# Broadcast loads of the second batch placed behind three groups of weight loads, and the last tile's output made quarter by quarter

### What does this kernel compute?

```python
mod = (silu(c) @ wmod).reshape(16, 6, 1, 1024)
sa, ca, ga, sb, cb, gb = mod split on axis 1
ga, gb = sign(g) * max(|g|, 0.25)
h = layernorm(x) * (1 + ca) + sa
x = x + ga * (x1 + corrected @ W_le + b_le)
h = layernorm(x) * (1 + cb) + sb
static = gelu(h @ W1.T) @ W2.T
dyn = sum over the 8 best routes of (h . U_sel) * Z * V_sel * gamma
x = x + gb * (static + dyn)
```

### Which lines change?

The three broadcast loads that stood together in tile 6 ahead of the third group of W2 loads now stand behind the third group (`bcga`), behind the fourth (`bcsb`) and at the start of tile 7 (`bccb`); the fourth broadcast load (`bcgb`, tile 8) moves from ahead of the third group to behind it. In the last tile the last W2 group and the dynamic part are run per quarter of the output (128 tokens x 512 columns), after all four loads of the group; VectorE forms each quarter and SyncE's queue stores it.

```diff
@@ -196,7 +196,7 @@
...
-        "w1_mm gelu out_mm x3m_c x3_c"
+        "w1_mm gelu out_mm x3m_c x3_c last_mm last_c last_d"
...
@@ -221,13 +221,15 @@
                         w2_load(sp, 16 * t + l)
                 if w == 1 and 0 < t and t + 1 < NT:
                     h2_transpose(sp, t + 1)
-                if w == 1 and t == TPB - 2:
+                if w == 2 and t == TPB - 2:
                     sp.wait_ge(S["rows_d"], 32)
                     sp.wait_ge(S["rows_e"], 32)
                     bc_load(sp, 1, 0, "bcga_d")
+                if w == 3 and t == TPB - 2:
                     bc_load(sp, 1, 1, "bcsb_d")
+                if w == 0 and t == TPB - 1:
                     bc_load(sp, 1, 2, "bccb_d")
-                if w == 1 and t == TPB:
+                if w == 2 and t == TPB:
                     sp.wait_ge(S["x3_c"], 2 * TPB)
                     bc_load(sp, 1, 3, "bcgb_d")
                 if w == 3 and 0 < t and t + 2 < NT:
@@ -235,8 +237,14 @@
             if t + 1 < NT:
                 for l in range(4):
                     w2_load(sp, 16 * (t + 1) + l)
+        for q in range(4):
+            b, t0 = tok(NT - 1, q // 2)
+            cols = slice(512 * (q % 2), 512 * (q % 2) + 512)
+            sp.wait_ge(S["last_c"], q + 1)
+            sp.dma_start(out=oh[b, t0:t0 + 128, cols], in_=xs[:, slot(NT - 1, q // 2), cols]).then_inc(S["last_d"], 16)
         for s in range(6):
-            sp.wait_ge(S[f"x_out{s}"], 16 * ((2 * NT - s + 5) // 6))
+            sp.wait_ge(S[f"x_out{s}"], 16 * ((2 * NT - 2 - s + 5) // 6))
+        sp.wait_ge(S["last_d"], 64)
 
     def wmod_load(sp, i):
         if i >= 4:
@@ -319,7 +327,6 @@
             out_store(pool, t - 1)
             if t + 2 < NT:
                 x_load(pool, t + 2)
-        out_store(pool, NT - 1)
 
     def x_load(pool, t):
         for g in range(2):
@@ -381,8 +388,10 @@
             pe_w2(pe, t, 2)
             if nxt:
                 pe_route(pe, n, 1)
-            pe_w2(pe, t, 3)
-            pe_dyn(pe, t)
+                pe_w2(pe, t, 3)
+                pe_dyn(pe, t)
+            else:
+                pe_last(pe, t)
 
     def pe_first(pe):
         for p in range(4):
@@ -660,6 +669,21 @@
                                        start=(w == 0 and i == 0 and j == 0), stop=False)
             mm.then_inc(S["w2_free"], 1)
 
+    def pe_last(pe, t):
+        pe.wait_ge(S["gelu"], 16 * t + 16)
+        for i in range(4):
+            pe.wait_ge(S[f"w2_d{i}"], 16 * (4 * t))
+        for g in range(2):
+            pe.wait_ge(S[f"zt{g}"], 16 * t)
+            for h in range(2):
+                for i in range(8):
+                    pe.matmul(bout[g][h], hid[:, 1, i, 128 * g:128 * (g + 1)], w2r[:, i // 2, i % 2, 512 * h:512 * (h + 1)],
+                              start=False, stop=False)
+                for k in range(4):
+                    mm = pe.matmul(bout[g][h], zt[:, k, 128 * g:128 * (g + 1)], vg[:, k, 512 * h:512 * (h + 1)],
+                                   start=False, stop=(k == 3))
+                mm.then_inc(S["last_mm"], 1)
+
     def pe_dyn(pe, t):
         if t == 0:
             pe.wait_ge(S["vg_c"], 4)
@@ -700,8 +724,7 @@
                     v_uv(v, m)
                 v_clip(v, n, 1)
                 v_top(v, n)
-        v_x3(v, NT - 1, 0)
-        v_x3(v, NT - 1, 1)
+        v_last(v, NT - 1)
 
     def v_first(v):
         v_norm1(v, 1)
@@ -875,6 +898,15 @@
         op.then_inc(S["x3m_c"], 1)
         v.drain()
         v.tensor_tensor(x, x, tmp[:], ALU.add).then_inc(S["x3_c"], 1)
+
+    def v_last(v, t):
+        for q in range(4):
+            g, cols = q // 2, slice(512 * (q % 2), 512 * (q % 2) + 512)
+            x = xs[:, slot(t, g), cols]
+            v.wait_ge(S["last_mm"], q + 1)
+            v.tensor_tensor(tmp[:, cols], bout[g][q % 2], bcg[:, 1, cols], ALU.mult)
+            v.drain()
+            v.tensor_tensor(x, x, tmp[:, cols], ALU.add).then_inc(S["last_c"], 1)
 
     def v_setup(v):
         for ci, val in enumerate((PI, PI / 2, 1.0, 0.0)):
```

### What did one profiled run look like?

One profiled execution on the slowest core, in us unless ns is written; L12 is line 12 of the kernel. 1 busy time (PEld: TensorE's weight loads), 2 busy tenths in 40 slices (PEclk: granted clock), 3 DMA queues, 4 the chain that ended last, 5 costly groups with the idle time before them and its releaser, 6 DMA issues.

```text
span 1372.0 us, 21702 instructions; the slowest of 8 cores (1364.6 to 1372.0 us)
## 1 busy us (share of the span) xinstructions
PE 1298.8 (95%) x7789; PEld 745.6 (54%) x7789; DVE 761.7 (56%) x1747; ACT 313.6 (23%) x465; POOL 51.6 (4%) x100
## 2 busy tenths in 40 slices
PE   7998758899999999999979999999999999999997
PEld 1222524365656666666636565666666565656574
DVE  2527155766565757575636656574756666556421
ACT  1211242321312121313112131313121212222220
POOL 1011001000000000000000000000000000000000
PEclk9988999999999999999989999999999999999999
DMA  9899997557566564547584655646464656472534
GB/s 288 296 229 200 205 208 170 162 131 204 142 167 180 145 171 140 177 141 195 102 231 131 185 161 142 173 141 191 138 188 119 194 123 209 129 215 101 182 123 148
DMA packets 128955, 235.87 MB, mean 172 GB/s; under 512 B 80355, under 2 KB 80663, under 8 KB 124370
## 3 DMA queue, kind: packets, MB, share of 16 engines
q1 hardware_dynamic: 114416, 179.68, 45.1%
q0 software_dynamic: 13536, 54.21, 17.2%
q10 hardware_dynamic: 898, 0.59, 0.3%
HBM read 211.05 MB, written 25.24 MB: 172 GB/s over the span
## 4 chain that ended last, share of the span: by engine, by line
PE 84%; DVE 6%; DMA 5%; DVEq 1%; issue 1%; ACT 1%; SPq 0%; ACTq 0%; POOL 0%; POOLq 0%
PE ps L638 30%; PE ps L658 30%; PE ps L530 5%; PE ps L673 4%; PE ps L616 4%; PE ps L619 4%; DMA vg<-V 3%; PE ps L590 2%; PE ps L587 2%; DMA w2r<-w2bf_scr 2%; PE ps L562 1%; DVE st L745 1%; DVE h2k L825 1%; DVE tmp L823 1%; PE ps L588 1%
## 5 line engine op out<-in xcount | busy, mean ns | idle before, releaser
L658 PE MATMUL ps<-w2r,hid 128*128 128x512 bf16 x2048 | 459.5, 382 | 35.6 <-DMA w2r<-W2T 22.8
L638 PE MATMUL ps<-h2t,w1t 128*128 128x256 bf16 x4096 | 463.7, 274 | 1.3 <-ACT h2t L1103 1.3
L638 PEld LDWEIGHTS ps<-h2t,w1t 128*128 128x128 bf16 x4096 | 397.2, 98 | 62.7 <-issue 8.6
L658 PEld LDWEIGHTS ps<-w2r,hid 128*128 128x128 bf16 x2048 | 199.4, 98 | 280.8 <-issue 53.0
L1221 ACT ACTIVATE hid<-ps 128x512 bf16<-128x512 f32 x256 | 152.8, 597 | 411.1 <-PE ps L638 411.0
L798 DVE TENSOR_TENSOR tmp<-ps,qsb 128x512 f32<-128x512 f32 x32 | 22.1, 691 | 169.4 <-ACT qsb L1197 169.3
L772 DVE TENSOR_SCALAR h1t<-h1t,sacol 128x256 bf16<-128x256 bf16 x128 | 34.2, 340 | 125.7 <-DMA h1t<-xnb 123.5
L745 DVE BATCH_NORM_STATS2 st<-xs 128x6 f32<-128x512 f32 x128 | 79.1, 681 | 13.4 <-DMA xs<-x 9.2
L874 DVE TENSOR_TENSOR tmp<-ps,bcg 128x512 f32<-128x512 f32 x64 | 41.2, 686 | 55.8 <-PE ps L673 53.0
L1203 ACT ACTIVATE hls<-ps 128x512 f32<-128x512 f32 x32 | 19.1, 597 | 223.6 <-PE ps L619 223.6
L616 PE MATMUL ps<-wgc,h2t 128*128 128x512 bf16 x256 | 61.5, 384 | 4.0 <-DVE rsb L837 2.4
(11 more groups left out here) (207 smaller groups left out, 887.8 us busy)
## 6 DMA issues: line engine op xcount, KB each, us to landing
w2r<-w2bf_scr SPq DMA_DIRECT2D x240, 512.0 KB, 4.7
xs<-x POOLq DMA_DIRECT2D x32, 512.0 KB, 6.7
out<-xs POOLq DMA_DIRECT2D x32, 512.0 KB, 2.9
w2r<-wmod SPq DMA_DIRECT2D x12, 1024.0 KB, 8.3
xs<-wmod SPq DMA_DIRECT2D x12, 1024.0 KB, 9.6
w1t<-W1T POOLq DMA_DIRECT2D x8, 1024.0 KB, 46.2
w2r<-W2T POOLq DMA_DIRECT2D x16, 512.0 KB, 17.7
w2bf_scr<-w2r SPq DMA_DIRECT2D x16, 512.0 KB, 8.7
```

The costliest lines, as they stand in the source:

```text
L638: mm = pe.matmul(psap[:, 2 + p % 2, T * j:T * (j + 1)], w1t[:, grp, c, o:o + 128], h2t[:, t % 2, c, :], start=(c == 0), stop=(c == 7))
L658: mm = pe.matmul(bout[g][h], hid[:, w % 2, 2 * i + j, 128 * g:128 * (g + 1)], w2r[:, k % 4, j, 512 * h:512 * (h + 1)], start=(w == 0 and i ...
```

### How fast was the old version?

| what | value |
|---|---|
| median of 3 runs (lowest, highest) | 1375.54 us (1374.59, 1376.89) |
| the profiled execution's own time | 1373.11 us |
| its span on the slowest core, core 6 | 1372.0 us |
| spans of the eight cores | 1364.6 to 1372.0 us |
| TensorE busy with matmuls | 1298.8 us, 95% of the span |
| VectorE, ScalarE, GpSimd busy | 761.7, 313.6, 51.6 us |
| share of TensorE in the chain that ended last | 84% |
| `w2r<-w2bf_scr` loads | 240 of 512 KB, median 4.7 us from issue to landing |
| `bcg<-bc_scr` loads | 4 of 512 KB, 6.5 to 14.4 us from issue to landing |
| TensorE's waits for `w2r` loads, 560 to 860 us, each core | 7.5 to 12.8 us |
| the same on cores 5 and 6, which have the longest spans | 10.4 and 12.8 us |

### Did it help?

Faster: a run takes 0.63% less time than it did.

| what | before | after |
|---|---|---|
| median time | 1375.54 us | 1367.75 us |
| after : before | | 0.9937, 95% interval 0.991 to 0.9963 |
| the profiled execution's own time | 1373.11 us | 1363.74 us |
| its span, and the slowest core | 1372.0 us, core 6 | 1362.7 us, core 3 |
| spans of the eight cores | 1364.6 to 1372.0 us | 1354.7 to 1362.7 us |

The account below looks back on a forecast made before the run. The prediction took TensorE, busy for 95% of the span, to bound the kernel. On the slowest core, 12 us back minus 4 (new border wait) minus 2 (end) leaves 6 to 7 us: 1369.0 us, range 1362.5 to 1374.0.

Parts of the forecast that it names:

- TensorE's two waits right behind the broadcast loads: Batch border: W2 loads queued behind broadcast loads; moving these gives back 14 to 15 us on core 6, 12 on core 5.
- TensorE's restart after the long wait: Batch border, core 6: 32 matmuls after the 10.21 us wait run slower than undisturbed ones, costing 1.35 us more.
- the delay of the transposes: Ahead of tile 7: transposes behind moved broadcast loads land some 6 us later, against 2.8 us of slack for uv.
- a price of 3.8 us for a broadcast load: SyncE's queue at the border: each further broadcast load ahead of a W2 load costs about 3.8 us.
- a new wait of about 3 us: Border after the moves: TensorE waits about 3 us because uv comes late, 4 us with a restart.
- a loss of 2 us: End of last tile: new wait of 4.8 us, 6 with restart, against about 4 saved after TensorE; net 2 lost.
- The total of 6 to 7 us: Whole kernel, slowest core: 12 us back, minus 4 for the new border wait, minus 2 at the end.
- the net 8 of the prediction: Border on the slowest core: 12 us given back minus 4 for the new wait with its restart.

### Why was the prediction right: the gain at the border and the loss at the end, with one wait priced too high?

The main cause: before, the four broadcast loads (512 KB each) stood in SyncE's queue ahead of W2 loads that TensorE needed at once, and made it wait 7.5 to 12.8 us per core. On core 6 the first W2 load behind the three broadcast loads was issued at 681.50, and TensorE could start on it at 696.80, 15.3 us later, where such a load takes 4.7 us to land in the median:

```profile
681.50 7.19 SPq L286 DMA_DIRECT2D w2r<-w2bf_scr  x4
```

Moved behind those W2 loads, one at a time, the broadcast loads hold up almost nothing: tiles 6 to 8, the stretch in which they are issued, went from between 228.7 and 234.3 us on the eight cores down to between 218.8 and 219.4 us. With the moves alone the kernel took 1364.07 us (ratio 0.9898); with the broadcast loads deleted from the kernel before, those tiles took 218.3 us on seven cores, three undisturbed tiles, and 218.8 on one. The new end of the last tile took 2 to 4 us of this back, so the whole change gave 0.9937: 1375.54 to 1367.75 us.

- The prediction read TensorE's two waits right behind the broadcast loads (10.21 and 2.55 us on core 6) as W2 loads queued behind them. It expected 14 to 15 us back on core 6 and 12 on core 5, restart included, and put the 12 into its sum. Right: the waits are gone but for one of 0.48 us on core 4, and tiles 6 to 8 became 15.2 us shorter on core 6, 11.4 on core 5 and about 12 on the median core. The Trainium skill, page "DMA: Bandwidth & Descriptors", section "Queues, rings and completion order", says that each DMA engine consumes the descriptors of a ring in ring order. The traces agree: with the three loads together behind the third group instead of ahead of it, the wait moved to the fourth, 5.17 us on the slowest core.
- It counted 1.35 us for TensorE's restart after the long wait. Right in kind, but low for the other cores: 32 undisturbed matmuls take 7.07 us, and the 32 after the long wait took 8.36 us on core 6 and 8.87 to 9.80 on the others, so the restart cost 1.3 to 2.7 us. On core 6 TensorE had been without work for 10.21 us; from 690 to 700 us the granted clock was 0.53 of full speed, and the first weight loads after the wait stand 0.43 us apart, one for each matmul of 512 columns, which is 1.2 GHz. The Trainium skill's page "TensorE: Matmul & The Clock Gate", section "Wait — 56ns, not 53.3ns?", gives 426.7 ns from matmul to matmul of 512 columns at that level and 215.7 ns at 2.4 GHz. The trace agrees: 0.43 us here, and 14.02 us for 64 undisturbed ones, 0.22 each. The weight loads:

```profile
697.18 0.15 PEld L658 LDWEIGHTS ps<-w2r,hid 128*128 128x128 bf16 x1 [0.27 <-issue]
697.61 0.15 PEld L658 LDWEIGHTS ps<-w2r,hid 128*128 128x128 bf16 x1 [0.28 <-issue]
```
- The step that failed in size is the delay of the transposes that now stand behind two of the moved loads. From a price of 3.8 us for a broadcast load the prediction put it at "some 6 us" (two at that price would be 7.6), took off 2.8 us by which `uv`, which VectorE makes from the transposed tile, is ready ahead of its use, and counted a new wait of about 3 us, 4 with a restart. Measured, the lead of `uv` over its use went from 1.6 to 3.0 us, one tile earlier on the same cores, to 0.25 to 0.9 us: a delay of only 1.2 to 2.7 us, which the lead took up. TensorE waited 0.2 to 0.8 us for the first result that follows `uv`, and tiles 6 to 8 cost 0.5 to 1.1 us over the 218.3 without broadcast loads. The likely reason is that the first load ran for a good part while the queue had nothing else due: on core 3 SyncE waited 5.9 us behind it for TensorE to free a W2 buffer, and in an undisturbed tile the DMA engines are busy for only 0.89 and then 0.71 of the 10 us around that place (610 to 620 us on core 6 before). No run separates this. With the three loads together the price does show: tile 6 took 76.7 to 81.5 us, against 72.8 undisturbed.
- It called the end of the last tile a loss of 2 us: a wait of 4.8 us for the last of four loads, 6 with a restart, against a tail shorter by 4. Right: wait 4.67 us and 1.6 us of restart (eight matmuls in 3.50 us, the next in 1.89), against 7.4 to 3.7 us from TensorE's last matmul to the end of the span. With the end alone changed, the last stretch, from the start of tile 14 to the end, grew from about 139.3 us to between 141.7 and 143.1 us, while the time moved by no more than its uncertainty (ratio 1.0013, 0.9997 to 1.0029). With the matmuls of the first three loads done ahead of the quarters, the wait was gone on seven cores and 1.1 us on the eighth, the stretch fell to 135.8 to 137.3 us and the time to 1361.22 us (ratio 0.9877).
- The total of 6 to 7 us came out as 8.7 by the ratio (0.0063 x 1375.54) and 7.8 between the medians. By the stretches it is 12 at the border less 3 at the end: the border gave 4 us more than the net 8 of the prediction, mainly because the new wait that was priced at 4 measured below one, while the end lost about one more than forecast. That the time of 1369.0 us came so near the measured 1367.75 is in part luck: these two misses point opposite ways, and the three runs of the changed kernel that the ratio compares lie between 1363.74 and 1367.75 us.

### What carries over to other kernels?

A bulk load that is not urgent belongs behind the loads that the bounding engine waits for next, one at a time: spread over several places these loads cost 0.5 to 1.1 us, three together behind one group 4 to 9 us. TensorE's long waits cost here 1.3 to 2.7 us more than their own length, for the restart, and the core that the prediction read had the least, so read such a term on every core. Before an order of work is changed to finish in pieces, look when the last input lands: a wait for all inputs at the first piece moves the landing of the last one onto the critical path, and here it cost more than the finer pieces saved. Judge such changes by stretches between marks in the trace, since the stretch ahead of the change moved by several us from run to run.

### What was not expected?

The stretch ahead of tile 6 differs by nearly as much as the whole gain: its end lay at 634.47 us on the slowest core before, at 637.55 after, and at 641.36 in the run without broadcast loads, though none of the edits touches it. The tiles after the border, in contrast, repeat closely: tiles 9 to 13 took 363.9 us on both slowest cores (1232.64 - 868.77 and 1220.67 - 856.80), and 363.9 to 364.9 us on every core of every profiled run.
